# Q and K strips filled by direct on-chip transfers instead of a round trip through DRAM; attention sums stored in two parts

### Which function is being tuned?

```python
def attn(x, Wq, bq, Wk, bk, Wv, bv, Wl, bl, Wo, bo):
    q = heads(x @ Wq + bq)                    # 16 heads of 8 channels
    k = heads((x @ Wk + bk) @ Wl + bl)
    v = heads((x @ Wv + bv) @ Wl + bl)
    a = softmax(einsum('bhqd,bhkd->bhqk', q, k) / sqrt(8), axis=-1)
    return merge(einsum('bhqk,bhkd->bhqd', a, v)) @ Wo + bo

def ffn(x, gate_w, gate_b, w1, b1, w2, b2, ln_g, ln_b):
    logits = (x @ gate_w + gate_b) / 0.9      # 8 experts, the best 2 kept
    p = softmax(where(in_top2, logits, -inf))
    y = einsum('bse,bsed->bsd', p, gelu(x @ w1 + b1) @ w2 + b2)
    return layernorm(y) * ln_g + ln_b

xn = layernorm(x)
out = x + attn(xn, ...) + ffn(xn, ...)
```

### Which lines change?

The three components of each channel now lie on neighbouring partitions of a strip: row 4r + c of a strip holds component c of channel r, the fourth row of each group is zero, and the last row (31) holds the maxima or -1. The columns of the weights are permuted so that a split Q or K, read partition by partition, fills every fourth partition of all strips in one transfer of 256 KB, from SBUF to SBUF; three such transfers for Q (ScalarE's queue) and three for K (SyncE's queue) replace six stores and eight loads per block. The zero rows are filled once at the start. The maxima go straight into the strips. The score products contract over 31 and 32 rows instead of 24 and 25. The sums of attention are stored in two parts: planes 0 to 2 at the end of the softmax half, plane 3 at the start of the next max half.

```diff
+        def by_strip(cols):
+            return cols.rearrange("k (j r g) -> k r g j", j=4, g=PL)
+        def by_row(cols):
+            return cols.rearrange("k (r g j) -> k r g j", j=4, g=PL)
+        def strips_of(t, side, c):
+            return t[c:P:4, side, :, :].bitcast(F32)
...
-            def store_hl(strips, t, src, stored):
-                for c in range(3):
-                    sp.dma_start(strips[:, 8 * c:8 * c + 8, :, :].rearrange("j r g n -> (r g) j n"),
-                                 t[:, src[c], :].bitcast(F32)).then_inc(stored, 16)
...
+            def load_k(b, c):
+                if c == 0:
+                    sp.wait_ge(k_split, 2 * b + 2)
+                    if b >= 2:
+                        sp.wait_ge(soft_scored, UNITS * (b - 1))
+                sp.dma_start(strips_of(Ks, b % 2, c), k_hl[:, (0, 1, 0)[c], :].bitcast(F32)).then_inc(k_in, 16)
+
+            def load_m(b, side):
+                sp.wait_ge(mT_ready, 2 * b + side + 1)
+                planes = slice(side * PL // 2, (side + 1) * PL // 2)
+                sp.dma_start(Qs[31:P:32, b % 2, planes, :].bitcast(F32), mT[:, side, :].bitcast(F32)).then_inc(m_loaded[side], 16)
+
+            def store_o(b, planes):
+                sp.wait_ge(o_out, PL * b + planes.stop)
                 for j in range(4):
-                    sp.dma_start(o_dram[:, :, j, :], o_sb[32 * j:32 * j + HD + 1, :, :]).then_inc(o_stored, 16)
+                    sp.dma_start(o_dram[:, planes, j, :], o_sb[32 * j:32 * j + HD + 1, planes, :]).then_inc(o_stored, 16)
...
             # SyncE, max half
-                store_o(b - 1)
+                store_o(b - 1, slice(PL - 1, PL))
...
                         if i == MT_STEPS[side]:
-                            store_m(b, side)
+                            load_m(b, side)
...
-                    if i == MT_STEPS[0] + 1:
-                        load_m(b, 0)
+                    if STRIPS_AT <= i < STRIPS_AT + 3:
+                        load_k(b + 1, i - STRIPS_AT)
...
-                load_m(b, 1)
             # SyncE, softmax half
-                if b + 2 < NB:
-                    store_q(b + 2)
-                    store_k(b + 2)
...
+                if b < NB - 1:
+                    store_o(b, slice(0, PL - 1))
                 load_residual(b)
             # SyncE, start
-            store_q(0)
-            store_k(0)
-            load_first_q()
+            sp.wait_ge(zeroed[0], 1)
+            for t in (Qs, Ks):
+                sp.dma_start(t[3:P:4, :, :, :].rearrange("x a g n -> x (a g n)").bitcast(F32), zero_src[0]).then_inc(zero_in, 16)
+            for c in range(3):
+                load_k(0, c)
+            sp.wait_ge(zero_in, 32)
             sp.wait_ge(strips_set, 1)
...
             # ScalarE
-            def load_qk(b, j):
-                if j == 0:
-                    act.wait_ge(q_stored, 48 * b + 48)
-                    act.wait_ge(k_stored, 48 * b + 48)
+            def load_q(b, c):
+                if c == 0:
+                    act.wait_ge(q_split, 2 * b + 2)
                     if b >= 2:
                         act.wait_ge(soft_scored, UNITS * (b - 1))
-                for strips, src in ((Qs, q_dram), (Ks, k_dram)):
-                    act.dma_start(strips[32 * j:32 * j + 24, b % 2, :, :].bitcast(F32), src[j]).then_inc(qk_loaded, 16)
+                act.dma_start(strips_of(Qs, b % 2, c), q_hl[:, (0, 0, 1)[c], :].bitcast(F32)).then_inc(q_in, 16)
...
             # ScalarE, start
-            load_first_k()
+            for c in range(3):
+                load_q(0, c)
             clear_first()
...
             # VectorE
-                nc.vector.tensor_copy(wq_hi[:, :], raw[:, 0, :]).then_inc(dve_const, 1)
+                nc.vector.tensor_copy(by_strip(wq_hi[:, :]), by_row(raw[:, 0, :])).then_inc(dve_const, 1)
...
+                nc.vector.tensor_copy(by_strip(raw[:, 10, :]), by_row(raw[:, 4, :]))
...
             # TensorE
-                        rows = slice(32 * (j + d), 32 * (j + d) + 24)
+                        rows = slice(32 * (j + d), 32 * (j + d) + 31)
...
-                        rows = slice(32 * (j + d), 32 * (j + d) + 25)
+                        rows = slice(32 * (j + d), 32 * (j + d) + 32)
```

More of the change, by code:

```diff
@@ L162, in dram @@
             return nc.dram_tensor(name, shape, F32).ap()
-        q_dram = dram("q_dram", [4, 24, PL, BLK + 16])[:, :, :, 0:BLK]
-        k_dram = dram("k_dram", [4, 24, PL, BLK + 16])[:, :, :, 0:BLK]
-        m_dram = dram("m_dram", [2, H // 2, BLK])
         o_dram = dram("o_dram", [HD + 1, PL, 4, BLK])
@@ L280, in build @@
         strips_set, ones_stored = sem("strips_set"), sem("ones_stored")
-        q_stored, k_stored, qk_loaded = sem("q_stored"), sem("k_stored"), sem("qk_loaded")
+        zero_in, q_in, k_in = sem("zero_in"), sem("q_in"), sem("k_in")
         max_scored, soft_scored, max_done = sem("max_scored"), sem("soft_scored"), sem("max_done")
         mT_ps_ready, mT_ready = sem("mT_ps_ready"), sem("mT_ready")
-        m_stored = [sem("m_stored0"), sem("m_stored1")]
         m_loaded = [sem("m_loaded0"), sem("m_loaded1")]
@@ L305, in build @@
         WREC_DMAS = 16 * 3
-        STRIPS = 16 * 8
+        STRIPS = 16 * 3
         LN1, MIX = 3, 5
+        O_DMAS = 16 * 8
         block = ctx.enter_context(nc.Block())
@@ L350, in after_tile @@
                     load_w(q + WB)
-            def store_hl(strips, t, src, stored):
-                for c in range(3):
-                    sp.dma_start(strips[:, 8 * c:8 * c + 8, :, :].rearrange("j r g n -> (r g) j n"),
-                                 t[:, src[c], :].bitcast(F32)).then_inc(stored, 16)
[L357 to L368, removed]
-                for j in range(4):
[L370 to L384, removed]
-                    sp.dma_start(o_dram[:, :, j, :], o_sb[32 * j:32 * j + HD + 1, :, :]).then_inc(o_stored, 16)
+            def load_k(b, c):
[4 more added lines that the diff above has]
+                sp.dma_start(strips_of(Ks, b % 2, c), k_hl[:, (0, 1, 0)[c], :].bitcast(F32)).then_inc(k_in, 16)
@@ L387, in load_num @@
             def load_num(b):
-                sp.wait_ge(o_stored, 64 * b + 64)
+                sp.wait_ge(o_stored, O_DMAS * (b + 1))
                 sp.dma_start(den_c[:, :], o_dram[HD].rearrange("g j (a c) -> (g j a) c", a=8)).then_inc(den_loaded, 16)
@@ L415, in max_half @@
                     for side in range(2):
-                        store_m(0, side)
                         load_m(0, side)
                     return
-                store_o(b - 1)
+                store_o(b - 1, slice(PL - 1, PL))
                 if b >= LAST:
@@ L452, in soft_half @@
                     store_out(c)
-                if b + 2 < NB:
-                    store_q(b + 2)
-                    store_k(b + 2)
                 if LAST <= b + 1 < NB:
                     for side in range(2):
-                        store_m(b + 1, side)
                         load_m(b + 1, side)
+                if b < NB - 1:
+                    store_o(b, slice(0, PL - 1))
                 load_residual(b)
@@ L463, in _ @@
                 load_first_x(b)
-            for dst, src in ((raw[:, 0, :], wq), (raw[:, 1, :], wk), (raw[:, 4, :], wlp), (cols[:, 0:1], bq)):
-                sp.dma_start(dst, src).then_inc(w_first, 16)
+            for dst, src in ((raw[:, 0, :], wq), (raw[:, 1, :], wk), (raw[:, 4, :], wlp), (cols[:, 0:1], bq.rearrange("(r g j) o -> j r (g o)", g=PL, j=4))):
+                sp.dma_start(dst, src, allow_slow_non_contiguous=True).then_inc(w_first, 16)
             for dst, src in ((gw_sb[:, :], gate_w), (gb_bc[:, :], gate_b.partition_broadcast(P)),
@@ L471, in _ @@
             load_x(1)
-            store_q(0)
-            store_k(0)
-            load_first_q()
+            sp.wait_ge(zeroed[0], 1)
[4 more added lines that the diff above has]
+            sp.wait_ge(zero_in, 32)
             sp.wait_ge(strips_set, 1)
-            sp.dma_start(Ks[24:P:32, :, :, :].rearrange("j a g n -> j (a g n)").bitcast(F32), minus).then_inc(ones_stored, 16)
+            sp.dma_start(Ks[31:P:32, :, :, :].rearrange("j a g n -> j (a g n)").bitcast(F32), minus).then_inc(ones_stored, 16)
             sp.wait_ge(dve_const, 5)
             sp.dma_start(wrec[:, :, B2:REC], b2_rows[:, :].unsqueeze(1).broadcast_to((E, P, D))).then_inc(wrec_stored, 16)
-            store_q(1)
-            store_k(1)
+            for c in range(3):
+                load_k(1, c)
             sp.dma_start(wo_sb[:, :], wo).then_inc(wo_in, 16)
@@ L657, in _ @@
         def _(act):
-            for dst, src in ((cols[:, 1:2], bk), (cols[:, 2:3], blp), (raw[:, 2, :], wv), (raw[:, 3, :], wl), (bv_col[:, :], bv)):
-                act.dma_start(dst, src).then_inc(w_first, 16)
+            for dst, src in ((cols[:, 1:2], bk), (cols[:, 2:3], blp.rearrange("(r g j) o -> j r (g o)", g=PL, j=4)), (raw[:, 2, :], wv), (raw[:, 3, :], wl), (bv_col[:, :], bv)):
```

(39 more changed lines are left out.)

### What does the profiler show before the change?

One profiled execution on the slowest core, in us unless ns is written; L12 is line 12 of the kernel. 1 busy time (PEld: TensorE's weight loads), 2 busy tenths in 40 slices (PEclk: granted clock), 3 DMA queues, 4 the chain that ended last, 5 costly groups with the idle time before them and its releaser, 6 DMA issues.

```text
span 941.0 us, 19766 instructions
## 1 busy us (share of the span) xinstructions
PE 809.3 (86%) x7149; PEld 583.5 (62%) x7149; DVE 624.5 (66%) x1238; ACT 493.5 (52%) x800; POOL 363.3 (39%) x368
## 2 busy tenths in 40 slices
PE   5678889888999899989989998998999999976874
PEld 4654675755857567675757666585775857554433
DVE  7875646866567655566656665664668877786683
ACT  4315557355665555636565564646556565632463
POOL 3274110056476002754505010103627072426754
PEclk9558999979999899999999999999999999995577
DMA  5779964846646457585655648375674857552122
GB/s 169 234 219 290 284 197 160 259 139 173 177 150 181 135 141 202 148 225 171 176 154 160 191 126 205 108 181 148 189 217 126 243 178 178 165 125 74 45 51 89
DMA packets 109822, 159.49 MB, mean 169 GB/s; under 512 B 20016, under 2 KB 60592, under 8 KB 109728
## 3 DMA queue, kind: packets, MB, share of 16 engines
q1 hardware_dynamic: 83120, 106.42, 39.3%
q10 hardware_dynamic: 18416, 35.02, 13.6%
q0 software_dynamic: 8192, 16.79, 6.3%
HBM read 94.87 MB, written 65.36 MB: 170 GB/s over the span
## 4 chain that ended last, share of the span: by engine, by line
PE 51%; DVE 18%; issue 13%; DMA 6%; POOL 5%; ACT 3%; SPq 2%; ACTq 1%; POOLq 0%; DVEq 0%
PE ab_ps L1465 14%; PE c_ps L1452 13%; PE ab_ps L1419 7%; DVE mx L1016 6%; POOL xs_dram L542 5%; PE s_ps L1406 3%; PE s_ps L1380 2%; PE ab_ps L1262 2%; DVE o_sb L1038 2%; DMA xs_dram<-prob 2%; PE ab_ps L1429 1%; PE ab_ps L1264 1%; PE ab_ps L1263 1%; PE ab_ps L1369 1%; PE c_ps L1380 1%
## 5 line engine op out<-in xcount | busy, mean ns | idle before, releaser
L728 ACT ACTIVATE prob<-s_ps 128x1024 f32<-128x1024 f32 x251 | 248.6, 1024 | 145.0 <-PE s_ps L1406 144.9
L1016 DVE TENSOR_REDUCE mx<-s_ps 128x4 f32<-128x1024 f32 x160 | 187.6, 1215 | 41.0 <-PE s_ps L1380 40.9
L721 ACT ACTIVATE h<-c_ps,w_buf 128x256 f32<-128x256 f32 x340 | 136.5, 471 | 148.5 <-PE c_ps L1452 148.3
L1452 PE MATMUL c_ps<-xgT,w_buf 128*128 128x256 f32 x680 | 168.7, 392 | 28.0 <-issue 15.8
L1465 PE MATMUL ab_ps<-w_all,h 128*128 x1360 | 176.3, 285 | 10.5 <-DVE mT L1024 5.6
L1465 PEld LDWEIGHTS ab_ps<-w_all,h 128*128 128x128 f32 x1360 | 164.6, 198 | 18.3 <-issue 16.4
L1452 PEld LDWEIGHTS c_ps<-xgT,w_buf 128*128 128x128 f32 x680 | 125.1, 194 | 50.6 <-issue 21.9
L1419 PE MATMUL ab_ps<-prob,V 128*16 128x256 f32 x2048 | 148.0, 410 | 8.1 <-ACT prob L728 3.9
L542 POOL DMA_INDIRECT xs_dram<-xn,dest x128 | 123.9, 968 | 53.7 <-issue 37.6
L558 POOL DMA_INDIRECT yg<-y_dram,dest x128 | 122.8, 959 | 42.6 <-issue 37.2
L570 POOL TENSOR_TENSOR num<-num,rden 128x512 f32<-128x512 f32 x15 | 19.1, 1271 | 292.4 <-DMA rden<-r_dram 292.4
(11 more groups left out here) (172 smaller groups left out, 864.9 us busy)
## 6 DMA issues: line engine op xcount, KB each, us to landing
w_buf<-wrec SPq DMA_DIRECT2D x85, 322.0 KB, 4.7
q_dram<-q_hl SPq DMA_DIRECT2D x48, 256.0 KB
k_dram<-k_hl SPq DMA_DIRECT2D x48, 256.0 KB, 2.7
Ks<-k_dram ACTq DMA_DIRECT2D x64, 192.0 KB
Qs<-q_dram ACTq DMA_DIRECT2D x60, 192.0 KB
xg<-xs_dram SPq DMA_DIRECT2D x85, 128.0 KB, 4.2
y_dram<-ysb SPq DMA_DIRECT2D x85, 128.0 KB
xs_dram<-yg ACTq DMA_DIRECT2D x10, 512.0 KB, 6.9
```

The costliest lines, as they stand in the source:

```text
L721: nc.scalar.activation(h[:, q % 2, c, :], c_ps[:, c // 2, c % 2 * TS:(c % 2 + 1) * TS], ACT.Gelu, bias=w_buf[:, q % WB, B1 + c:B1 + c + 1] ...
L728: nc.scalar.activation(prob[:, n % PSLOTS], soft_banks(b, n), ACT.Exp, scale=SCALE).then_inc(exp_done, 1)
L1016: nc.vector.tensor_reduce(mx[:, 2 * s:2 * s + 2, 4 * g + j:4 * g + j + 2].rearrange("p u j -> p j u"), banks.rearrange("p j (u k) -> p j u ...
L1452: last = nc.tensor.matmul(c_ps[:, c // 2, c % 2 * TS:(c % 2 + 1) * TS], w_buf[:, q % WB, c * P:(c + 1) * P], xgT[:, q % 2, :], start=True, ...
```

### How fast was the old version?

| what | value |
|---|---|
| time, median of 3 runs (lowest to highest) | 946.5 us (945.32 to 951.3) |
| profiled execution, its own time | 942.74 us |
| its span in the profile | 941.0 us |
| TensorE matmuls busy | 809.3 us (86%) |
| VectorE busy | 624.5 us (66%) |
| ScalarE busy | 493.5 us (52%) |
| GpSimd busy | 363.3 us (39%) |
| DMA moved | 159.49 MB in 109,822 packets, mean 169 GB/s |
| granted TensorE clock, mean | 0.91 |
| chain that ended last | PE 51%, DVE 18%, issue 13%, DMA 6%, POOL 5%, ACT 3% |

### Faster or slower?

The edit saved 3.8% of the run time.

The changed kernel takes 911.43 us (median; 910.86 to 912.92) against 946.16 us for the kernel before on the same chip: a ratio of 0.9624, 95% interval 0.9588 to 0.9661. The gain of 35 us is almost three times the 13 us forecast. The profiled span falls from 941.0 to 909.9 us.

The account below looks back on a forecast made before the run. The prediction took TensorE to bound the kernel in its middle and summed 3 (middle) + 3 (clear) + 5 (near 96 us) + 2 (end) = 13 us, from 946.5 to about 934 us, range 920 to 946.

Parts of the forecast that it names:

- The middle: Middle blocks: removed DRAM round trip almost all hidden already, so only about 3 us gained over all of them.
- Less traffic: Middle blocks: six stores and eight loads become six transfers per block; with shorter ScalarE issue, about 3 us gained.
- The start: Start of the run: earlier clear of the scattered-row buffer, 3 us, and delay near 96 us removed, about 5 us.
- the clear of the scatter buffer: Start: ScalarE issues this clear some 7 us earlier; VectorE's routing soon the next bound, so 3 us gained.
- a gap near 96 us: Near 96 us: 4.95 us before ScalarE may issue strip loads, after SyncE's stores; its cause goes, about 5 us.
- The end: Near the end: three planes of the sums stored earlier, only a quarter left; about 2 us gained.
- The other side: Experts' half: K transfers on SyncE's queue and three-plane wait lose 1.5 us per block, about 957 us; slower 0.09.

### Why was the prediction wrong?

The way was right and the size was not: 13 us of gain were forecast, 35 us measured, 911.43 us against a range that began at 920.

The main cause of the measured outcome is in the middle of the run: the experts' weights had been landing late, and no longer do. Seven middle blocks took 384.5 us and now take 365.0; in them TensorE waited 14.7 us in 12 waits for weights, and now not at all. The other 4.8 us of that stretch are no wait: the same 3258 TensorE instructions were busy for 350.8 us and now are for 346.0. Of this 2.9 us lie in the product that had been waiting for the weights (143.7 us summed over its instructions, now 140.8); why it took longer is not shown.

Behind the late weights was no single piece of the old data path. Three parts of it were put back, one at a time and with each transfer still into 32 partitions: Q and K through DRAM (365.1 us for the seven blocks), all strip transfers on ScalarE's queue (365.3), the sums stored whole (366.6, with 0.8 us of waits for weights). None brought more of the waits back. All three together gave 369.4 us. With all three and the loads cut into 24 and 8 partitions it was 382.4 us, with 11.3 us of waits for weights; cut evenly into 16 and 16, with the same number of transfers and bytes on the same queue, 372.7 us and 4.4 us. So with the rest of the old path in place the uneven use of the DMA engines costs 9.7 us, by the difference between the two cuts. Without the rest it costs 3.1 us at most: the direct transfers cut into 24 and 8 gave 368.1 against 365.0. It takes the two together: strip loads that leave part of the sixteen engines out, in the very half in which the weights are loaded, and a weight load that uses all sixteen and lands with the slowest. The old trace shows it in one load, issued at 406.21 us: four engines were done by 409.39, the eleven others on record between 411.96 and 414.65, and TensorE went on at 414.74. In most other late loads the split is not that clear, and that the last engines were late because of the strips rests on the two cuts.

The cut kernels stand in for the old one and are not it: they have twelve strip loads a block where it had eight, and their cut alone, when even, costs 3.3 us. Some 2 us of the 19.5 were not reproduced by any variant.

The points of the prediction in turn:

- The middle, 3 us, since the round trip through DRAM was taken to be almost all hidden. This is the step that failed; the middle measured 19.5 us. The strips were indeed prefetched a block ahead and nobody waited for them; the prediction took that to mean that they cost nothing. It read a DMA share of 0.68 as room to spare, where the share was an average of 0.54, 0.94 and 0.50 over 12, 22 and 24 us. And it named the maxima as the longest waits, by the total (20.1 us over the whole run), and passed over a second wait of 15.8 us ahead of the experts' product, to which the view gives no cause.
- Less traffic, as the reason for these 3 us. Bytes were not the point: with the old stores added again, unread, the kernel took 908.17 us and the seven blocks 365.2; with the strips stored to DRAM and read back from there in whole loads they took 365.1.
- The start, 8 us: 3 from the clear of the scatter buffer, which was to go out some 7 us earlier, and 5 from a gap near 96 us. The mechanism was right, its parts were mis-sized. The clear was issued only 3.1 us earlier but took 10.27 us instead of 14.56, so that it ended 7.4 us earlier. As forecast, routing became the next bound: GpSimd's wait of 16.1 us for the clear became one of 9.7 us for VectorE. The first series of scatters then ended 6.4 us earlier, and the write of V for block 2, behind all of this, came 5.7 us earlier. In these two profiles the clear gave more than its 3 us, and the gap nothing that can be seen. Single profiles do not settle it: in the variants, which start almost as the changed kernel does, that write came between 129.8 and 134.4 us, which would make the gain 5 to 10 us.
- The end, about 2 us from the earlier store of the sums. The size was right: from V of block 13 on 3.6 us were gained, and with the sums stored whole again, alone, 2.2 of them were lost (183.9 us against 181.7). The place was not the one named. The prediction had read the store on the chain at 832 us, and the 2.2 us lie behind V of block 15, which the kernel before wrote at 863 us.
- The other side: K on SyncE's queue delays weights and rows and the wait for three planes holds up the residual load, 1.5 us a block. (14 blocks of it less the 8 us of the start would give 959.5 us and not 957.) It did not happen: with K moved to ScalarE's queue the seven blocks took 365.3 us, and without the wait for three planes 366.6, against 365.0.

The sum fails by one term: with 19.5 us in place of 3 for the middle, the forecast would have been about 29 us of gain.

### What carries over to other kernels?

A transfer that nobody waits for can still set the time of one that somebody does, since both use the same DMA engines: before calling a prefetch hidden, look at what else must land in its window and at the DMA share of that window. A wait that the profile puts down to "issue" ahead of a product that reads loaded data is to be set beside the landing of that data, before it is left out of a sum. And count partitions: where many loads into 24 of them share a window with full-width loads, count completion records to see whether part of the engines is left out, and try an even form. Here, in kernels otherwise alike, it was worth 9.7 us in seven blocks.

### What did the runs show of the hardware?

A full-width load does not land when most of its engines are done: in the seven middle blocks the completions of a 322 KB weight load were up to 5.5 us apart with loads into 24 partitions beside it, and at most 1.9 us apart in the changed kernel. How many engines a transfer used can be counted in the trace: 12.9 records per transfer into 24 partitions, 15.9 per transfer into 32. The mean share of the DMA engines does not tell whether their work is even: it was 0.59 over the seven blocks with strip loads cut into 24 and 8 partitions and 0.61 with the even cut, while TensorE's waits for weights were 11.3 us and 4.4. That placing the same transfers on the other of two queues made no difference (365.0 and 365.3 us for the seven blocks) agrees with the Trainium skill ("DMA: Bandwidth & Descriptors", section "Issuing engines are not separate DMA queues"), which says that all of them end on the same engines.
